# Graph attention on one core: ScalarE builds the selection matrix and weighs half of v head by head

## The edit

The 0/1 matrix is no longer one VectorE comparison of 128x512 for each unit. ScalarE now computes |column - rel| with four activations of 128x128 (`distance`, with -rel as the bias of each partition, for which setup stores rel negated), and then relu(1 - that) in one activation of 128x512 (`select`). VectorE's `weigh` covers two of a unit's four tiles. For the other two ScalarE scales 128x32 pieces, one for each tile and head, in place: 16 activations for each unit (`weigh_heads`), each with a column of the exponentials as its scale. `sum_pair` waits for VectorE's half with its first pair of tiles and for ScalarE's half with its second. ScalarE makes the matrix one unit further ahead than VectorE did.

```diff
-                nc.scalar.copy(columns(g.rel), tp[n % 2][:, 0:P])
+                nc.scalar.activation(columns(g.minus_rel), tp[n % 2][:, 0:P], ACT.Copy, scale=-1.0)
...
+HALF = UNIT // 2
...
+        apart = t.sb("apart", [P, 2, UNIT, P])
...
-            def select(n):
-
-                after(dve, summed, 2 * (n - RING) + 2)
-                nc.vector.tensor_tensor(onehot[:, n % RING, :, :], bcast(g.iota_row[:, None, :], [P, UNIT, P]),
-                                        bcast(g.rel[:, n * UNIT:(n + 1) * UNIT][:, :, None], [P, UNIT, P]),
-                                        ALU.is_equal).then_inc(selected, 1)
...
             def weigh(n):
-                rows = kv[:, n % RING, :, D:2 * D].rearrange("p s (h d) -> p s h d", d=DH)
-                ex = kv[:, n % RING, :, 2 * D:ROW][:, :, :, None]
+
+                rows = kv[:, n % RING, 0:HALF, D:2 * D].rearrange("p s (h d) -> p s h d", d=DH)
+                ex = kv[:, n % RING, 0:HALF, 2 * D:ROW][:, :, :, None]
                 dve.wait_ge(ex_in, n + 1)
-                nc.vector.tensor_tensor(rows, rows, bcast(ex, [P, UNIT, HEADS, DH]), ALU.mult).then_inc(weighed, 1)
+                nc.vector.tensor_tensor(rows, rows, bcast(ex, [P, HALF, HEADS, DH]), ALU.mult).then_inc(weighed, 1)
...
-            for n in range(AHEAD):
-                select(n)
...
-                if n + AHEAD < UNITS:
-                    select(n + AHEAD)
...
         @block.scalar
         def _(act):
+            def distance(n):
+
+                after(act, selected, n - 1)
+                for s in range(UNIT):
+                    last = nc.scalar.activation(apart[:, n % 2, s, :], g.iota_row[:], ACT.Abs,
+                                                bias=g.minus_rel[:, n * UNIT + s:n * UNIT + s + 1])
+                last.then_inc(apart_ready, 1)
+
+            def select(n):
+
+                act.wait_ge(apart_ready, n + 1)
+                after(act, summed, 2 * (n - RING) + 2)
+                nc.scalar.activation(onehot[:, n % RING, :, :], apart[:, n % 2, :, :], ACT.Relu, bias=1.0, scale=-1.0).then_inc(selected, 1)
...
+            def weigh_heads(n):
+
+                act.wait_ge(ex_in, n + 1)
+                act.wait_ge(kv_in[n % RING], 16 * UNIT * (n // RING + 1))
+                for s in range(HALF, UNIT):
+                    for h in range(HEADS):
+                        part = kv[:, n % RING, s, D + h * DH:D + (h + 1) * DH]
+                        last = nc.scalar.activation(part, part, ACT.Copy, scale=kv[:, n % RING, s, 2 * D + h:2 * D + h + 1])
+                last.then_inc(heads_weighed, 1)
...
-            for n in range(AHEAD):
-                copy_turned(n)
-            for n in range(UNITS + 2):
+            for n in range(AHEAD + 1):
+                distance(n)
+                select(n)
+                if n < AHEAD:
+                    copy_turned(n)
+            distance(AHEAD + 1)
+            for n in range(UNITS + WEIGH_LAG):
                 if n % 4 == 1 and 5 <= n <= UNITS + 1:
                     grow(n // 4 - 1)
                     exps(n // 4 - 1)
+                if n + AHEAD + 1 < UNITS:
+                    select(n + AHEAD + 1)
                 if n + AHEAD < UNITS:
                     copy_turned(n + AHEAD)
+                if n + AHEAD + 2 < UNITS:
+                    distance(n + AHEAD + 2)
                 if n % 4 == 1 and 5 <= n <= UNITS + 1:
                     place(n // 4 - 1)
+                if 0 <= n - WEIGH_LAG < UNITS:
+                    weigh_heads(n - WEIGH_LAG)
...
             def sum_pair(m, k):
...
-                if k == 0:
-                    pe.wait_ge(weighed, m + 1)
+                pe.wait_ge(heads_weighed if k else weighed, m + 1)
```

More of the change, by code:

```diff
@@ L523, in edge_phase @@
         w_in, cleared, chain = t.sem("ed_w_in"), t.sem("ed_cleared"), t.sem("ed_chain")
+        apart_ready = t.sem("ed_apart")
         selected, turned, oT_ready = t.sem("ed_selected"), t.sem("ed_turned"), t.sem("ed_oT")
@@ L529, in edge_phase @@
         topped, expd, ex_back, ex_in = t.sem("ed_topped"), t.sem("ed_expd"), t.sem("ed_ex_back"), t.sem("ed_ex_in")
+        heads_weighed = t.sem("ed_heads_weighed")
         weighed, summed, accd = t.sem("ed_weighed"), t.sem("ed_summed"), t.sem("ed_accd")
@@ L1591, in program @@
             t = Tools(nc, edge_ctx)
-            g.rel = t.sb("rel", [P, TSTEPS_UP])
+            g.minus_rel = t.sb("minus_rel", [P, TSTEPS_UP])
             g.ew = t.sb("ew", [P, TSTEPS_UP])
```

## The computation

```python
ep = ef @ We + be
scores = jnp.einsum('ehd,ehd->eh', q[dst], k[src] + ep[:, None, :]) * scale
scores = scores * ew[:, None]
m = jax.ops.segment_max(scores, dst, num_segments=n)
ex = jnp.exp(scores - m[dst])
s = jax.ops.segment_sum(ex, dst, num_segments=n)
attn = ex / s[dst]
out = jax.ops.segment_sum(attn[:, :, None] * v[src], dst, num_segments=n)
```

## Where the time went without the edit

| what | value |
|---|---|
| time, median of 3 runs | 3057.21 us (3054.44 to 3064.65) |
| time of the profiled execution | 3057.48 us |
| its span in the profile | 3055.7 us |
| VectorE busy, whole span | 2027.0 us (66%) |
| TensorE (matmul) busy | 2356.7 us (77%) |
| ScalarE busy | 610.9 us (20%) |
| GpSimd busy | 1219.9 us (40%) |

### Profiler output for the unedited kernel

The page is one execution under the profiler, slowest core; times in us unless marked ns, Lnnn a source line. Parts: engine busy times, 40 slices in busy tenths (PEclk is TensorE's granted clock), DMA queues, the critical chain, the costliest instruction groups (busy, mean ns, idle before and its releaser), DMA issues. The chain is left out here.

```text
span 3055.7 us, 40189 instructions
## 1 busy us (share of the span) xinstructions
PE 2356.7 (77%) x10888; PEld 1913.6 (63%) x10889; DVE 2027.0 (66%) x3644; ACT 610.9 (20%) x1433; POOL 1219.9 (40%) x1113
## 2 busy tenths in 40 slices
PE   0098887777777777777778877999999800799997
PEld 0065666666666666666666665678888800688886
DVE  4355999999999999999999997433333330222221
ACT  0321111111111111111111111333333322233332
POOL 0000756556555555655655650000000047244444
PEclk9599889999999989999988997899999555899998
DMA  3922756666666656656656652100000612244443
GB/s 112 227 94 103 229 170 177 173 174 174 173 174 175 173 171 175 176 167 178 177 170 172 176 166 71 55 27 21 17 17 21 212 64 103 54 69 72 69 69 55
DMA packets 249163, 385.83 MB, mean 126 GB/s; under 512 B 41607, under 2 KB 179464, under 8 KB 248906
## 3 DMA queue, kind: packets, MB, share of 16 engines
q0 software_dynamic: 91552, 259.90, 32.0%
q1 hardware_dynamic: 143114, 109.65, 12.0%
q10 hardware_dynamic: 14368, 14.74, 2.1%
HBM read 320.47 MB, written 63.71 MB: 126 GB/s over the span
## 5 line engine op out<-in xcount | busy, mean ns | idle before, releaser
L576 POOL DMA_INDIRECT kv_rows<-kv_table,src x880 | 926.5, 1053 | 822.8 <-PE sum_ps L835 396.1
L835 PE MATMUL sum_ps<-kv_rows,onehot 128*128 128x264 f32 x1760 | 526.0, 426 | 332.7 <-DVE r L682 332.7
L835 PEld LDWEIGHTS sum_ps<-kv_rows,onehot 128*128 128x128 f32 x1760 | 346.0, 206 | 438.2 <-issue 381.2
L795 PE MATMUL q_ps<-r,onehotT 128*128 x1760 | 501.7, 412 | 0.6 <-issue 0.2
L795 PEld LDWEIGHTS q_ps<-r,onehotT 128*128 128x128 f32 x1760 | 343.1, 206 | 61.1 <-issue 13.8
L743 ACT COPY onehotT<-turn_ps 128x512 f32<-128x512 f32 x220 | 128.7, 585 | 1005.8 <-PE turn_ps L778 1005.8
L1463 POOL DMA_INDIRECT out<-res_m,x_m x112 | 190.7, 1703 | 258.0 <-DVE res_m L1488 233.2
L611 DVE TENSOR_TENSOR kv_rows<-kv_rows,q_ps 128x512 f32<-128x512 f32 x440 | 280.3, 679 | 0.0
L604 DVE TENSOR_TENSOR kv_rows<-kv_rows,ep_ps 128x1024 f32<-128x1024 f32 x220 | 266.4, 1211 | 9.8 <-DMA kv_rows<-kv_table,src 9.8
L673 DVE TENSOR_TENSOR kv_rows<-kv_rows 128x1024 f32<-128x1024 f32 x220 | 267.1, 1214 | 6.2 <-ACT kv_rows L759 5.3
L617 DVE TENSOR_REDUCE raw_scores<-kv_rows 128x32 f32<-128x1024 f32 x220 | 266.9, 1213 | 0.2
(11 more groups left out here) (235 smaller groups left out, 2972.7 us busy)
## 6 DMA issues: line engine op xcount, KB each, us to landing
ef<-in_ef_d SPq DMA_DIRECT2D x440, 64.0 KB
slots_table<-zeros ACTq DMA_DIRECT2D x2, 7196.0 KB, 52.6
x_m<-slots_table SPq DMA_DIRECT2D x56, 257.0 KB, 2.7
kv_rows<-kv_table,src POOLq DMA_INDIRECT x880, 3.9
kv_table<-kv SPq DMA_DIRECT2D x50, 256.0 KB, 2.0
pens<-pens_scratch SPq DMA_DIRECT2D x55, 192.0 KB
expert_w<-in_E SPq DMA_DIRECT2D x2, 4096.0 KB, 21.2
out<-r SPq DMA_DIRECT2D x1, 6528.0 KB, 23.3
```

Source lines behind the costliest of these rows:

```text
L576: nc.gpsimd.indirect_dma_start(out=kv[:, n % RING, s, 0:2 * D], out_offset=None, in_=a.kv_d, in_offset=bass.IndirectOffsetOnAxis(ap=g.src[ ...
L795: last = nc.tensor.matmul(q_ps[h % Q_BANKS][:, s * D:(s + 1) * D], onehotT[:, n % 2, 2 * half + s, :], g.q[:, bass.ds(win, 1), :].rearrang ...
L835: last = nc.tensor.matmul(sum_ps[step % 2][:, 0:ACC], onehot[:, m % RING, 2 * k + j, :], kv[:, m % RING, 2 * k + j, D:ROW], start=(j == 0) ...
```

## Timing with the edit

The kernel now needs 5.8% less time.

The changed kernel takes 2874.56 us (median of 4 runs, 2865.8 to 2899.05), the kernel before 3055.82 us in the same comparison: a ratio of 0.942, 95% interval 0.9355 to 0.9487. That is 181 us less.

What follows compares the result with a forecast made beforehand. VectorE bounded the edge stage at 7.14 us a unit; afterwards ScalarE's 5.9 to 6.1 us plus 0.4 to 0.5 us of waits gives 6.5 us. Over 220 units that saves 132 us: 2925 us, range 2865 to 3010.

Steps and rivals of the forecast that it cites:

- VectorE bounds the stage, so what it loses comes off the time: Edge stage: VectorE, busy 393.12 of 400 us, sets the unit's 7.14 us, 7.02 of them its own.
- Size of the relief: VectorE in the edge stage: loses a 0.68 us comparison and 0.61 us of multiplication, counted as 1.2 us a unit.
- ScalarE's sum: ScalarE in the edge stage: sixteen scalings at 0.21 us, four distances at 0.29, relu 0.6, old 0.82: 5.9 to 6.1 us.
- ScalarE becomes the fullest engine: Edge stage: ScalarE at 5.9 to 6.1 us a unit comes out hardly over VectorE at about 5.85.
- The 0.4 to 0.5 us that were allowed for waits: Edge stage: ScalarE and VectorE meet once a group; waits add 0.4 to 0.5 us, giving 6.5 us a unit.
- 132 were forecast: Edge stage: 0.6 us saved on each of 220 units gives 132 us.
- The rest of the kernel stays: Outside the edge stage: no change in time expected.
- VectorE waits once a group for the placed exponentials: Edge stage: VectorE waits for ScalarE's placed exponentials, in front of which a relu and four distances now stand.
- The way to a slower kernel, activations that don't overlap: ScalarE: sixteen scalings at 0.3 us without overlap, some 7.6 us a unit, kernel about 3150 us; slower by over 0.3%: 0.09.

## Afterwards

### Why the prediction was right

The direction was right, and the 2875 us lie inside the range of 2865 to 3010 us, near its fast end; the forecast was 2925 us.

- **VectorE bounds the stage, so what it loses comes off the time: right, and the main cause.** Its work fell from 7.02 to 5.91 us a unit and the unit from 7.14 to 6.30 us, and the edge stage as a whole from 1576.6 to 1402.3 us, 174 us less. Two runs show that VectorE still sets the pace. Leaving all sixteen scalings out of ScalarE left the unit at 6.30 us and the time at 2877.23 us, and taking 0.25 us a unit more off VectorE took 61 us off the time (2813.23 us).
- **Size of the relief: 1.2 us forecast, 1.11 measured.** The comparison lasts 0.68 us and gave 0.58 us, because neighbours on VectorE overlap by about 0.08 us. The halved multiplication was counted as half of 1.215 us, 0.61 us, but half as large it still lasts 0.682 us, so it gave 0.53 us.
- **ScalarE's sum: 5.9 to 6.1 us forecast, 5.80 measured.** Each new term was sized a little low: sixteen scalings took 3.49 us (0.22 apart, forecast 0.21), four distances 1.27 us (forecast 1.16), the relu 0.62 us. With the old 0.82 us they add up to 6.2 us; they also overlap each other by about 0.1 us where one kind of work follows another, and that brings the busy time to 5.80 us. The Trainium skill, "ScalarE: Activation LUTs", section "What ACT_TABLE_LOAD costs", gives 186 ns plus 0.833 ns an element for an activation with immediate scale and bias, about 93 ns more for each pointer operand, and an overlap of about 93 ns between neighbours; by that page, an estimate, the scaling lasts 306 ns and starts every 213 ns. The trace agrees: 314 ns, and one every 0.22 us.
- **"ScalarE becomes the fullest engine", with the waits added on top of its 6.1 us: this step failed.** It gave 6.5 us a unit against 6.30 measured. VectorE stayed the fuller of the two (5.91 against 5.80 us), and the waits come on top of VectorE's list: 5.91 us of work and 0.39 us idle. The 0.4 to 0.5 us that were allowed for waits, put on top of the 5.85 us forecast for VectorE, would have met the 6.30 us. ScalarE's new work mostly filled time in which it had stood waiting: between 400 and 1600 us its wait for the shifted scores shrank from 217.1 to 26.7 us and its wait for the turned matrix from 767.8 to 69.0 us. The edge stage gave 174 us where 132 were forecast, 42 of the 50 us by which the forecast was too slow.
- **"The rest of the kernel stays": not quite.** The stages behind the edge stage took 1156.7 us and not 1171.9, though their code is the same; their first 200 us had a granted TensorE clock of 0.93 and not 0.85. Those 15 us were in nobody's sum. Without them, an estimate from these numbers, the time would be near 2890 us, still inside the range.
- **VectorE waits once a group for the placed exponentials: right.** The forecast named the relu and the four distances ahead of the copies. The wait is 0.21 us a unit, and putting the copies ahead of the distances took it from 40.0 to 5.3 us (between 400 and 1600 us) and the time from 2874.56 to 2844.3 us.
- **What the forecast didn't see: the two halves are of unequal worth.** With the weighing alone moved the kernel took 2940.73 us, 115 us less than before; with the selection alone, 2999.55 us, 56 us less, for nearly the same work off VectorE. The selection brings its own wait. It puts 1.2 us of distances in front of the copies, and TensorE hands the exponentials back 0.3 to 0.4 us later counted from the shifted scores (2.24 to 2.36 us against 1.98). The traces show where the second comes from: VectorE's comparison stood between adding the sums, for which TensorE waits, and the shifted scores. With it, in the kernel before and with the weighing alone moved, TensorE starts its next sums 1.44 us before the shifted scores are ready; in all six kernels without it, 0.84 us before. What that costs in time was not measured by itself.
- **The way to a slower kernel, activations that don't overlap: did not happen.** They last 0.31 us each, as feared, but overlap by a third.

### What to carry to other kernels

When two engines come out nearly level, don't put the waits on the one with the longer estimated list: ask which list the others wait for, and take work out of each in turn to see it. Here, work moved to an idle engine cost by where it stands in that engine's list more than by its length: 3.5 us a unit at the end of the list cost nothing in the steady part of the stage, and 1.2 us ahead of four copies of 0.46 us cost 30 us in all. Measure the changed stage by itself, and not only the whole kernel: 15 of the 187 us between the two profiles fell in stages that nobody had changed. When moved work gains half of what it freed, look at the once-a-group round trips and put what answers them first.

### What the runs showed of the hardware

Short activations overlap: of sixteen in place on 128x32, each 314 ns long with a scale column, one started every 0.22 us (3.49 us for all), and the same holds for the four 128x128 distances of 394 ns (1.27 us for all).

Abs, Relu and Copy ran between the exponentials of the edge stage without a load of activation tables: the groups of the changed kernel show one such load of 1.28 us for the whole stage, as before. The Trainium skill, "ScalarE: Activation LUTs", section "Table sets: the hidden batching unit", says that cheap functions such as these are in every table set; this trace agrees.

Instructions that follow each other on VectorE overlap by about 0.08 us: a multiplication of 128x1024 lasts 1.215 us, and the next instruction starts 1.13 us after it. A multiplication of half the size lasts 0.682 us, more than half.

The granted TensorE clock of the edge stage was 0.94 with the whole change and 0.99 in the run in which VectorE weighed one tile of a unit, with about the same TensorE busy share (345 of 400 us in both). Between 400 and 1600 us it fell to the low level 27 times in the first kernel and 9 times in the second, each time within 2 us of the once-a-group shifted scores, where TensorE had just stood idle (1.73 us on average in the first kernel, 1.50 us in the second). In single stretches the same four matmuls took 0.60 us at a granted clock of 1.00 and 1.06 us at 0.50. Where the low clock falls between two engines that wait for each other, it costs time on VectorE: with the selection alone moved and the copies first it fell there in 41 of 44 groups, and 28.7 us of VectorE's wait stayed.

Behind the edge stage, the same code took 1171.9 us with a granted clock of 0.85 in its first 200 us, and 1156.7 us with 0.93.
